# Six slots of exponentials in place of four in the second pass of a two-layer attention kernel

## The chip, the cores and the metric

The kernel runs on all 8 cores of one Trainium2 chip; each core has its own engines and its own on-chip memory. TensorE multiplies matrices, ScalarE (ACT in the profile) applies exponentials and copies, VectorE (DVE) adds and reduces, GpSimd (POOL) does side work and issues the adding DMAs, and SyncE (SP) issues the other DMAs. The metric is the device time of the slowest core, in microseconds. No core waits for another one: each reads its own input and writes its own part of the output.

## The reference

Two attention layers, one after the other, on an input of 2 images with 64 channels and 96 x 96 positions (9216 positions an image):

```python
# layer 0, per image; xf is (64, 9216), inner width 32
g, theta, phi = Wg @ xf + bg, Wt @ xf + bt, Wp @ xf + bp
scores = theta.T @ phi                       # (9216, 9216)
att = softmax(scores, axis=-1)
x = Wo @ (att @ g.T).T + bo + xf
# layer 1, on that x; q and k have 8 channels, v has 64
attn = softmax(q.T @ k, axis=-2)             # (9216, 9216)
x = v @ attn.T + x
```

## The kernel before, in words

Four cores share an image. Each computes the whole of layer 0 for its image, and in layer 1 the 2304 positions that are its own. Everything stays on chip between the layers. The kernel has four stages.

**Pass one** (lines 410 to 461, 651 to 677, 813 to 823) finds the greatest score of each of the 9216 positions. TensorE makes scores from `th` and `psd`, ScalarE and VectorE reduce them. `psd` is a tensor of 128 partitions x 9216 columns which only this pass reads as such. The negated maxima become two more rows of `th`.

**Pass two** (lines 472 to 537, 698 to 716, 836 to 850, 1020 to 1033) makes the exponentials and multiplies them with `g`. The 9216 columns are taken in three thirds of 3072, and in each third a loop runs over the 72 tiles of 128 positions of `ph`. One turn of it is called a pair here, because it holds two units of 1536 columns; there are 3 x 72 = 216 pairs, numbered from 0. For each pair:

- TensorE makes 3072 columns of scores in six matmuls (`scores0`, line 478) into six of the eight banks of PSUM, two banks a time, for the next pair, and then multiplies the exponentials of this pair with the tile of `g` (`products0`, line 487), summed up over the third in the last two banks.
- ScalarE takes the exponential of two banks a time (line 713), three instructions a pair, and writes it into `p0`. `p0` has four slots of one unit each, that is, two pairs.
- VectorE adds the exponentials, unit by unit, to running sums `psum_p` (line 850): all four quarters of a unit, or three where a DMA adds the fourth.
- GpSimd issues that DMA (line 1029), which adds the last quarter of one unit of each pair, apart from the first and the last two pairs of a third, to one of two running sums that lie in the first 768 columns of `psd` (`q3_sums`). It is issued when the exponentials of the unit are there, and after the DMA two pairs before has landed.

ScalarE may overwrite a slot when its products, its sum and its DMA are done (`slot_free`, line 690): with four slots the exponentials of pair p wait for all that reads pair p-2. At the end of a third, TensorE adds up the running sums over the partitions (`column_sums`, lines 499 and 501), ScalarE copies the products and the sums out (lines 682 and 688), and VectorE inverts the sums (line 831) and scales the products (line 834), in the middle of the next third.

**The change** between the layers (lines 539 to 585, `CHANGE`) projects back and makes q, k and v of layer 1. q lies in the first 32 partitions of `psd` from here on. The other partitions of it must be zero: SyncE writes zeros into partitions 32 to 95 of 768 columns each, eleven times during pass two (`zero_rows`, line 368; partitions 96 to 127 are zero since the start), and into partitions 32 to 127 of the first 768 columns after the last column sums. Then it moves q and k in (line 364) as they become ready, in the order of its queue. The first scores of layer 1 wait for all of these zeros (`q_zero`) and for the first moves (`q_in`).

**Layer 1** (lines 563 to 630, 750 to 773, 863) takes 72 tiles of nine chunks: scores by TensorE, their maximum by VectorE, exponentials by ScalarE, products by TensorE.

The order of instructions on each engine is the order in which the code is written; semaphores tie the engines together.

Of the kernel before, what the change touches and what calls it, by code (L numbers as in the profile page):

```python
# [11 lines left out]
F32 = mybir.dt.float32  # L12
# [29 lines left out]
def attention_kernel(nc, x, wpack, out):  # L42
# [21 lines left out]
    UW = 3 * BANK  # L64
    THIRDS = N // (2 * UW)
    QW = UW // 4
    ZW = 2 * QW
    P_SLOTS = 4
    TT = T // THIRDS
    B_UNITS = THIRDS * T * 2  # L70
    assert THIRDS * 2 * UW == N

    X1 = H // QW
    X_SETS = X1 // 4
    X_SET = H // X_SETS
# [69 lines left out]
    with ctx:  # L145
        def sb(name, shape, dt=F32, stack=ctx):
            return stack.enter_context(nc.sbuf_tensor(name, shape, dt))
# [9 lines left out]
        warm_exp = sb("warm_exp", [128, 1])  # L157
        x_sb = sb("x_sb", [128, H])
        th = sb("th", [K, N], F32R)
        psd = sb("psd", [K, N], F32R)  # L160
        with ExitStack() as l0:
            ph = sb("ph", [K, N], F32R, l0)
            gT = sb("gT", [128, T * D], F32, l0)
            part = sb("part", [128, T, AU], F32, l0)
            negmax = sb("negmax", [128, T], F32, l0)
            nmh = sb("nmh", [128, T], F32R, l0)
            nml = sb("nml", [128, T], F32, l0)
            nmT = sb("nmT", [TT, THIRDS, 2, 128], F32R, l0)
            with ExitStack() as pass_a:
                absd = sb("absd", [128, AU, 2, BANK], F32, pass_a)  # L170
                raw = sb("raw", [P3, 2 * (CH - 2) + RAW, BANK], F32, pass_a)
                phi_raw = sb("phi_raw", [P3, BANK], F32, pass_a)
            with ExitStack() as pass_b:
                p0 = sb("p0", [128, P_SLOTS, UW], F32, pass_b)
                psum_p = sb("psum_p", [128, 2, 2, 4, QW], F32, pass_b)
                z_sb = sb("z_sb", [128, 2, QW], F32, pass_b)
                yn = sb("yn", [128, 2 * THIRDS, QW], F32, pass_b)
# [131 lines left out]

            return sum(by_dma(k) for k in range(g % 2, g + 1, 2))  # L310

        def q3_sums(u):
            return psd[:, u * QW:(u + 1) * QW].bitcast(F32)

        def exps_of(g):
            return 3 * (g // 2) + 2 + g % 2
# [21 lines left out]
        @block.sync  # L338
        def _(sp):
            sp.dma_start(w[:, 0:W_FIRST], wpack[:, 0:W_FIRST]).then_inc(w_in, 16)  # L340
            for k in range(PARTS):
                sp.dma_start(x_sb[:, k * PW:(k + 1) * PW], x[:, k * PW:(k + 1) * PW]).then_inc(x_in[k], 16)
            sp.dma_start(w[:, W_FIRST:W_COLS], wpack[:, W_FIRST:W_COLS]).then_inc(w_rest_in, 16)
            sp.wait_ge(warm_zero, 1)
            for rest in (th, psd):
                sp.dma_start(rest[P3:K, :].bitcast(F32).rearrange("p (a n) -> p a n", n=128),
                             warm[P3:K, :].unsqueeze(1).broadcast_to((K - P3, N // 128, 128))).then_inc(rest_zero, 16)


            for third in range(THIRDS):  # L350
                if third < THIRDS - 1:
                    sp.wait_ge(d_read, RING.index(("maxima", third)) + 1)
                else:
                    sp.wait_ge(nm_copied, 1)
                for k in range(2):
                    sp.dma_start(th[P3 + k:P3 + k + 1, third * TT * 128:(third + 1) * TT * 128].bitcast(F32)
                                 .rearrange("a (t n) -> a t n", n=128),
                                 nmT[:, third, k, :].bitcast(F32)).then_inc(nm_in[third], 16)

            def move(dst, group, at, end):
                h = group % 2
                return sp.dma_start(dst[0:D, h * H + at:h * H + end].bitcast(F32),
                                    qk[D * group:D * group + D, at:end].bitcast(F32))

            def zero_rows(k, first, last):
                return sp.dma_start(psd[first:last, k * ZW:(k + 1) * ZW].bitcast(F32).rearrange("p (a n) -> p a n", n=128),
                                    warm[0:last - first, :].unsqueeze(1).broadcast_to((last - first, ZW // 128, 128)))

            for k in range(1, N // ZW):
                sp.wait_ge(p_summed, 32 * k)
                zero_rows(k, D, P3).then_inc(q_zero, 16)
            sp.wait_ge(z_mm, THIRDS)
            zero_rows(0, D, K).then_inc(q_zero, 16)
            for k in range(X_SETS):
                sp.wait_ge(qk_done, 4 * (k + 1))
                move(psd, 0, k * X_SET, (k + 1) * X_SET).then_inc(q_in[k], 16)
                move(psd, 1, k * X_SET, (k + 1) * X_SET).then_inc(q_in[k], 16)
# [12 lines left out]

        @block.tensor
        def _(pe):
# [87 lines left out]
            def products0(g):  # L482
                i = g % (2 * T)
                t = i // 2
                for q in range(4):

                    mm = nc.tensor.matmul(ps[D * q:D * q + D, 6 + g % 2, 0:QW], gT[:, t * D:(t + 1) * D],  # L487
                                          p0[:, g % P_SLOTS, q * QW:(q + 1) * QW],
                                          start=(i < 2), stop=False, skip_group_check=True)
                mm.then_inc(p_used, 1)  # L490

            def column_sums(third):

                pe.wait_ge(p_summed, (third + 1) * 2 * T)
                pe.wait_ge(y_copied, third + 1)
                for u in range(2):
                    pe.wait_ge(q3_added[u], 16 * dma_sums((third + 1) * 2 * T - 2 + u))
                    for q in range(4):
                        mm = nc.tensor.matmul(ps[D * q:D * q + D, 6 + u, 0:QW], ones[:, :], psum_p[:, third % 2, u, q, :],
                                              start=True, stop=(q < 3), skip_group_check=True)  # L500
                    mm = nc.tensor.matmul(ps[3 * D:4 * D, 6 + u, 0:QW], ones[:, :], q3_sums(u),
                                          start=False, stop=True, skip_group_check=True)
                mm.then_inc(z_mm, 1)

# [58 lines left out]
            def scores1(r):  # L563
                _, t, j = SLOTS[r]
                if t == 0 and j in (0, 3, 6):
                    pe.wait_ge(q_in[j // 3], 16 * (3 if j == 0 else 2))
                if t == 0 and j == 0:
                    pe.wait_ge(q_zero, 16 * (N // ZW))
                for c in range(2):
                    at = CHUNKS[j][c] * BANK  # L570
                    mm = nc.tensor.matmul(buffer(r)[:, c, :], th[:, t * 128:(t + 1) * 128], psd[:, at:at + BANK],  # L571
                                          start=True, stop=True)
                mm.then_inc(t_mm, 1)

# [58 lines left out]
        def _(act):  # L633
# [61 lines left out]
                    if by_dma(g):  # L695
                        act.wait_ge(q3_added[g % 2], 16 * dma_sums(g))

            p_pairs = p0[:, :, :].rearrange("p s n -> p (s n)")
            for e in range(3 * B_UNITS // 2):
                pair, j = divmod(e, 3)  # L700
                third, t = divmod(pair, T)
# [10 lines left out]
                at = pair * 2 % P_SLOTS * UW + j * 2 * BANK  # L712
                nc.scalar.activation(p_pairs[:, at:at + 2 * BANK], ps[:, 2 * j:2 * j + 2, :].rearrange("p a n -> p (a n)"),  # L713
                                     ACT.Exp).then_inc(p_exp, 1)
            products_out(THIRDS - 1)
            sums_out(THIRDS - 1)
# [62 lines left out]
        def _(dve):  # L779
# [56 lines left out]
            for g in range(B_UNITS):  # L836
# [5 lines left out]
                mine = p0[:, g % P_SLOTS, 0:n * QW].rearrange("p (q n) -> p q n", q=n)  # L842
# [113 lines left out]
        def _(pool):  # L956
# [63 lines left out]
            for g in range(B_UNITS):  # L1020
                if by_dma(g):
# [5 lines left out]
                    source = p0[:, g % P_SLOTS, 3 * QW:4 * QW]  # L1027
                    if i // 2 > 2:
                        nc.gpsimd.dma_start(q3_sums(g % 2), source, accum_op=ALU.add).then_inc(q3_added[g % 2], 16)  # L1029
                    else:  # L1030
                        if third:
                            pool.wait_ge(z_mm, third)
                        nc.gpsimd.dma_start(q3_sums(g % 2), source).then_inc(q3_added[g % 2], 16)

            def weigh_v(i):
                tiles = GROUPS[i]
# [100 lines left out]
```

## Time and profile before

| | |
|---|---|
| time, median of 3 runs | 1897.11 us (1895.75 to 1910.96) |
| the profiled execution | 1907.05 us |
| its span on the slowest core (core 7) | 1905.3 us |
| spans of the eight cores | 1891.0 to 1905.3 us |
| busy on core 7 | TensorE 93%, VectorE 95%, ScalarE 91%, GpSimd 20% |
| pass two on core 7 | exponentials from 424.78 us on, the last three from 1096.85 us on |

The times are those of the slowest core. The profiled execution is one execution, read on its slowest core unless another is named; its time is its span and 1.8 us around it. Busy shares are averages over the four stages, which have different limits, so that a stage is read from its own rows. A wait in the profile is named after what ended it.

### The profile page before, as it was taken

Reading aid. Unit: us, or ns where it says so; the run is one execution under the profiler, and the core shown is the slowest. Engines: PE = TensorE matmul, PEld = TensorE weight load, DVE = VectorE, ACT = ScalarE, POOL = GpSimd, SP = SyncE. Lnnn points to the kernel's source line nnn. Section 1 sums busy time; section 2 is a strip of 40 time slices with the busy share of each in tenths; the row PEclk is TensorE's granted clock in tenths of the full one; section 3 lists DMA queues with packets and bytes.
Section 4 is the critical chain, followed back from the end, with each engine's and each line's share of the span. In section 5 each row is a group of like instructions: output and inputs, shape, how many; then the busy total and the mean of one; then the engine's idle time right before and its main releaser. Section 6 shows DMA issues by size and latency. Waiting matters only on the chain.

```text
span 1905.3 us, 26017 instructions; the slowest of 8 cores (1891.0 to 1905.3 us)
## 1 busy us (share of the span) xinstructions
PE 1764.4 (93%) x9314; PEld 894.5 (47%) x9314; DVE 1816.0 (95%) x1946; ACT 1734.7 (91%) x2410; POOL 376.8 (20%) x485
## 2 busy tenths in 40 slices
PE   9999999999999999999999988788888888888888
PEld 6777766664444444444444443333333333333333
DVE  6899999999999999999999989999999999999998
ACT  7888888889998899998998969999999999999997
POOL 3372221002222222221222211000001000000010
PEclk8888999999999999999999998999999999999999
DMA  5000000003444244442443320000000000000000
GB/s 111 1 1 1 1 1 2 1 1 62 69 71 67 52 66 69 70 68 49 72 71 63 64 60 0 1 1 1 1 1 1 1 1 1 1 0 1 1 1 13
DMA packets 41754, 53.12 MB, mean 28 GB/s; under 512 B 3976, under 2 KB 39512, under 8 KB 41560
## 3 DMA queue, kind: packets, MB, share of 16 engines
q0 software_dynamic: 29328, 40.71, 13.0%
q1 hardware_dynamic: 12296, 10.75, 2.7%
q8 instruction: 73, 1.20, 0.3%
q14 instruction: 57, 0.47, 0.1%
HBM read 2.90 MB, written 0.59 MB: 2 GB/s over the span
## 4 chain that ended last, share of the span: by engine, by line
PE 54%; ACT 27%; issue 9%; DVE 8%; DMA 2%; POOL 0%; ACTq 0%; POOLq 0%; DVEq 0%
PE ps L415 18%; ACT ps L772 18%; PE ps L478 15%; PE ps L487 13%; DVE negm L863 5%; ACT p_third L772 4%; PE ps L571 2%; ACT p_late L772 2%; ACT p L713 2%; PE ps L460 2%; DMA psd<-p 2%; ACT p_early L772 1%; PE ps L593 1%; DVE absd L819 1%; PE ps L615 1%
## 5 line engine op out<-in xcount | busy, mean ns | idle before, releaser
L863 DVE TENSOR_REDUCE negm<-ps 128x1 f32<-128x1024 f32 x648 | 739.9, 1215 | 15.3 <-PE ps L571 14.7
L713 ACT ACTIVATE p<-ps 128x1024 f32<-128x1024 f32 x648 | 615.9, 1027 | 57.6 <-PE ps L478 34.4
L850 DVE TENSOR_TENSOR psum_p<-p,psum_p 128x1536 f32<-128x1536 f32 (+1 forms) x426 | 637.6, 1558 | 21.0 <-ACT p L713 20.7
L571 PE MATMUL ps<-psd,th 128*128 128x512 f32 x1296 | 480.0, 453 | 117.5 <-ACT ps L772 66.0
L772 ACT ACTIVATE ps<-ps,negm 128x1024 f32<-128x1024 f32 x432 | 470.2, 1088 | 4.6 <-DVE negm L863 4.0
L819 DVE CUSTOM_DVE_ANT_1 absd<-ps,absd 128x920 f32<-128x920 f32 (+1 forms) x360 | 380.3, 1115 | 29.3 <-PE ps L415 26.9
L415 PE MATMUL ps<-psd,th 128*128 128x460 f32 (+3 forms) x1440 | 388.5, 416 | 2.7 <-DVE part L819 1.7
L571 PEld LDWEIGHTS ps<-psd,th 128*128 128x128 f32 x1296 | 196.8, 191 | 382.7 <-ACT ps L772 228.8
L478 PE MATMUL ps<-th,ph 98*128 98x512 f32 x1296 | 368.5, 416 | 8.4 <-ACT p L713 6.3
L658 ACT ACTIVATE absd<-ps 128x920 f32<-128x920 f32 (+1 forms) x360 | 329.3, 940 | 29.6 <-PE ps L415 15.4
L487 PE MATMUL ps<-p,gT 128*32 128x384 f32 x3456 | 323.7, 492 | 2.5 <-ACT z_sb L688 1.8
L415 PEld LDWEIGHTS ps<-psd,th 128*128 128x128 f32 (+1 forms) x1440 | 262.5, 201 | 123.4 <-DVE part L819 59.3
L478 PEld LDWEIGHTS ps<-th,ph 98*128 98x128 f32 x1296 | 224.5, 188 | 193.8 <-ACT p L713 152.5
L1029 POOL DMA_DIRECT2D psd<-p x201 | 172.7, 860 | 452.8 <-ACT p L713 436.3
L487 PEld LDWEIGHTS ps<-p,gT 128*32 128x32 f32 x3456 | 90.0, 109 | 164.6 <-issue 160.0
L1070 POOL COPY p_extra<-p_third 128x256 f32<-128x256 f32 x72 | 28.8, 400 | 511.9 <-ACT p_third L772 511.9
L593 PE MATMUL ps<-p_late,vw 128*64 128x256 f32 x768 | 127.2, 412 | 3.0 <-DVE vw L924 3.0
L772 ACT ACTIVATE p_late<-ps,negm 128x1024 f32<-128x1024 f32 x96 | 106.9, 1114 | 12.0 <-POOL scaled L1017 10.5
L772 ACT ACTIVATE p_third<-ps,negm 128x1024 f32<-128x1024 f32 x72 | 80.3, 1116 | 4.1 <-DVE negm L863 3.9
L772 ACT ACTIVATION_READ_ACCUMULATOR ps<-ps,negm 128x1 f32 x432 | 83.5, 193 | 0.0
L593 PEld LDWEIGHTS ps<-p_late,vw 128*64 128x64 f32 x768 | 38.9, 137 | 73.8 <-issue 69.7
L593 PE MATMUL ps<-p_early,vw 128*64 128x256 f32 x384 | 63.3, 409 | 0.0
(98 smaller groups left out, 628.0 us busy)
## 6 DMA issues: line engine op xcount, KB each, us to landing
psd<-p POOLq DMA_DIRECT2D x207, 192.0 KB, 3.0
x_sb<-x SPq DMA_DIRECT2D x9, 256.0 KB, 6.7
psd<-warm SPq DMA_DIRECT2D x11, 192.0 KB, 2.9
th<-warm SPq DMA_DIRECT2D x1, 1152.0 KB, 14.2
psd<-warm SPq DMA_DIRECT2D x1, 1152.0 KB, 19.5
psd<-qk SPq DMA_DIRECT2D x6, 192.0 KB, 3.0
th<-qk SPq DMA_DIRECT2D x1, 576.0 KB, 6.9
out<-x_sb SPq DMA_DIRECT2D x2, 256.0 KB, 2.1
```

What stands on the lines that cost most here:

```text
L415: mm = nc.tensor.matmul(banks[:, c, 0:AW[u]], th[0:rows, t * 128:(t + 1) * 128], psd[0:rows, k * H + col:k * H + col + AW[u]], start=True, ...
L478: mm = nc.tensor.matmul(ps[:, b, :], ph[0:P3 + 2, t * 128:(t + 1) * 128], th[0:P3 + 2, at:at + BANK], start=True, stop=True)
L487: mm = nc.tensor.matmul(ps[D * q:D * q + D, 6 + g % 2, 0:QW], gT[:, t * D:(t + 1) * D], p0[:, g % P_SLOTS, q * QW:(q + 1) * QW], start=(i ...
L571: mm = nc.tensor.matmul(buffer(r)[:, c, :], th[:, t * 128:(t + 1) * 128], psd[:, at:at + BANK], start=True, stop=True)
L593: mm = nc.tensor.matmul(ps[C * h:C * h + C, 6 + k, c * PW1:(c + 1) * PW1], vw[:, t % KEPT, h, :], p1(t)[:, h, k * BANK + c * PW1:k * BANK ...
L658: nc.scalar.activation(absd[:, k % AU, :, 0:AW[u]], banks[:, :, 0:AW[u]], ACT.Abs).then_inc(d_read, 1)
L713: nc.scalar.activation(p_pairs[:, at:at + 2 * BANK], ps[:, 2 * j:2 * j + 2, :].rearrange("p a n -> p (a n)"), ACT.Exp).then_inc(p_exp, 1)
L772: nc.scalar.activation(to, scores, ACT.Exp, bias=negm[:, s, n, j:j + 1], accum_out=ssum[:, s, n, j:j + 1]).then_inc(t_exp, 1)
L819: nc.vector.tensor_tensor_reduce(out=d, in0=ps[:, 4 * (g % 2):4 * (g % 2) + 2, 0:AW[u]], in1=d, scale=1.0, scalar=-3.0e38, op0=ALU.add, op ...
L850: nc.vector.tensor_tensor(total, mine, total, ALU.add).then_inc(p_summed, 1)
L863: nc.vector.tensor_reduce(negm[:, s, n, j:j + 1], buffer(r).rearrange("p a n -> p (a n)"), AX.X, ALU.max, negate=True).then_inc(t_max, 1)
L1029: nc.gpsimd.dma_start(q3_sums(g % 2), source, accum_op=ALU.add).then_inc(q3_added[g % 2], 16)
```

## The change

`p0` gets a third pair, so that the exponentials of pair p wait for all that reads pair p-3. There is no new memory for it: when pass one is over, `psd` is given up, and the same memory holds `q3` (768 columns, the running sums of the DMAs, where they were before) and behind it `p0_more` (3072 columns, the third pair; pairs 0, 3, 6 and so on lie there). The remaining 5376 columns are zeroed during pass two, in 14 pieces of 384 columns and 96 partitions. The 3072 columns of `p0_more` can be zeroed only when the last pair in them, pair 213 of 0 to 215, has been read by all; the first 768 columns, as before, after the last column sums. After pass two the memory is called `qs` and holds q, as `psd` did.

```diff
-    ZW = 2 * QW
-    P_SLOTS = 4
+    P_SLOTS, P_PAIRS = 6, 3
+    FREED = 2 * QW + 2 * UW
+    ZERO_EACH = 28
+    ZEROS = (N - FREED) // QW + 2
...
-        psd = sb("psd", [K, N], F32R)
+        with ExitStack() as pass_a:
+            psd = sb("psd", [K, N], F32R, pass_a)
+        with ExitStack() as pass_b:
+            q3 = sb("q3", [128, 2, QW], F32, pass_b)
+            p0_more = sb("p0_more", [128, 2 * UW], F32, pass_b)
+        qs = sb("qs", [K, N], F32R)
...
-                p0 = sb("p0", [128, P_SLOTS, UW], F32, pass_b)
+                p0 = sb("p0", [128, P_PAIRS - 1, 2 * UW], F32, pass_b)
...
-        def q3_sums(u):
-            return psd[:, u * QW:(u + 1) * QW].bitcast(F32)
+        def p_pair(pair):
+            k = pair % P_PAIRS
+            return p0[:, k - 1, :] if k else p0_more[:, :]
+
+        def p_of(g):
+            return p_pair(g // 2)[:, g % 2 * UW:(g % 2 + 1) * UW]
...
-            for k in range(1, N // ZW):
-                sp.wait_ge(p_summed, 32 * k)
-                zero_rows(k, D, P3).then_inc(q_zero, 16)
+            for k, at in enumerate(range(FREED, N, QW)):
+                sp.wait_ge(p_summed, ZERO_EACH * (k + 1))
+                zero_rows(at, at + QW).then_inc(q_zero, 16)
+            g = 2 * (B_UNITS // 2 - P_PAIRS) + 1
+            sp.wait_ge(p_used, g + 1)
+            sp.wait_ge(p_summed, g + 1)
+            for u in range(2):
+                sp.wait_ge(q3_added[u], 16 * dma_sums(g - 1 + u))
+            zero_rows(2 * QW, FREED).then_inc(q_zero, 16)
             sp.wait_ge(z_mm, THIRDS)
-            zero_rows(0, D, K).then_inc(q_zero, 16)
+            zero_rows(0, 2 * QW).then_inc(q_zero, 16)
...
-                    pe.wait_ge(q_zero, 16 * (N // ZW))
+                    pe.wait_ge(q_zero, 16 * ZEROS)
...
                 if j < 2:
                     slot_free(2 * pair + j - P_SLOTS)
```

In the products, the sums and the DMAs, `p0[:, g % P_SLOTS, ...]` becomes `p_of(g)[:, ...]`, and `q3_sums(u)` becomes `q3[:, u, :]`. The order on TensorE, ScalarE, VectorE and GpSimd stays as it was. Only SyncE's queue gets other instructions. It stood so at the end of pass two (`warm` is a tile of zeros):

```order
L368 DMA psd<-warm 64x6x128 [waits p_summed] x11
L368 DMA psd<-warm 96x6x128 [waits z_mm]
L364 DMA psd<-qk 32x1536 [waits qk_done]
L364 DMA psd<-qk 32x1536
L364 DMA th<-qk 32x1536
```

And in the changed kernel the same place on SyncE's queue is this:

```order
L380 DMA qs<-warm 96x3x128 [waits p_summed] x14
L380 DMA qs<-warm 96x24x128 [waits q3_added0,q3_added1,p_summed,p_used]
L380 DMA qs<-warm 96x6x128 [waits z_mm]
L376 DMA qs<-qk 32x1536 [waits qk_done]
L376 DMA qs<-qk 32x1536
```

Eleven pieces of 192 KB have become fourteen of 144 KB, and one of 1152 KB now stands ahead of the one of 288 KB and of the moves of q.

## Rows read from the trace of the kernel before

**Rows 1.** Time line of ScalarE, core 7: start, us, instruction, count, [idle before <-releaser].

```profile
424.78 2.85 ACT L713 ACTIVATE p<-ps 128x1024 f32<-128x1024 f32 x3 [3.86 <-PE ps L478]
...
486.88 2.86 ACT L713 ACTIVATE p<-ps 128x1024 f32<-128x1024 f32 x3 [0.17 <-PE ps L478]
...
526.14 2.85 ACT L713 ACTIVATE p<-ps 128x1024 f32<-128x1024 f32 x3 [0.16 <-PE ps L478]
...
585.30 5.61 ACT L713 ACTIVATE p<-ps 128x1024 f32<-128x1024 f32 x6 [1.44 <-DMA psd<-p]
...
647.09 2.85 ACT L713 ACTIVATE p<-ps 128x1024 f32<-128x1024 f32 x3 [0.16 <-PE ps L478]
...
656.81 2.85 ACT L713 ACTIVATE p<-ps 128x1024 f32<-128x1024 f32 x3 [1.33 <-PE ps L478]
...
662.84 2.85 ACT L713 ACTIVATE p<-ps 128x1024 f32<-128x1024 f32 x3 [0.16 <-PE ps L478]
667.69 1.02 ACT L713 ACTIVATE p<-ps 128x1024 f32<-128x1024 f32 x1 [2.00 <-DVE psum_p L850]
...
679.91 2.86 ACT L713 ACTIVATE p<-ps 128x1024 f32<-128x1024 f32 x3 [0.17 <-PE ps L478]
...
1096.85 2.86 ACT L713 ACTIVATE p<-ps 128x1024 f32<-128x1024 f32 x3 [0.17 <-PE ps L478]
```

**Rows 2.** Time line of TensorE's matmuls, core 7, one turn of the loop.

```profile
493.73 1.50 PE L487 MATMUL ps<-p,gT 128*32 128x384 f32 x16
495.16 1.67 PE L478 MATMUL ps<-th,ph 98*128 98x512 f32 x6
496.76 1.50 PE L487 MATMUL ps<-p,gT 128*32 128x384 f32 x16
```

**Rows 3.** Time line of VectorE, core 7, behind the two inversions of the second third.

```profile
665.83 50.02 DVE L850 TENSOR_TENSOR psum_p<-p,psum_p 128x1536 f32<-128x1536 f32 x34
717.07 17.85 DVE L850 TENSOR_TENSOR psum_p<-p,psum_p 128x1152 f32<-128x1152 f32 x12 [1.23 <-ACT p L713]
```

**Rows 4.** Waits, core 7: waiter <- releaser: us in total, times, longest.

```profile
ACT p L713 <- DMA psd<-p: 18.1, 18, 1.7
...
ACT p L713 <- DVE psum_p L850: 4.6, 4, 2.0
```

**Rows 5.** Time line of ScalarE, core 0: first and last pair of pass two.

```profile
411.20 2.85 ACT L713 ACTIVATE p<-ps 128x1024 f32<-128x1024 f32 x3 [3.88 <-PE ps L478]
...
1085.26 2.85 ACT L713 ACTIVATE p<-ps 128x1024 f32<-128x1024 f32 x3 [0.16 <-PE ps L478]
```

**Rows 6.** DMA issues of the page: KB each, median us from issue to landing.

```profile
psd<-warm SPq DMA_DIRECT2D x11, 192.0 KB, 2.9
...
psd<-warm SPq DMA_DIRECT2D x1, 1152.0 KB, 19.5
...
psd<-warm SPq DMA_DIRECT2D x1, 288.0 KB, 3.3
```

**Rows 7.** Time line of SyncE's queue around the change, core 7.

```profile
1107.11 0.64 SPq L368 DMA_DIRECT2D psd<-warm  x1
1116.30 1.72 SPq L364 DMA_DIRECT2D psd<-qk  x2
```

**Rows 8.** Time line of TensorE's matmuls, core 7: the first scores of layer 1.

```profile
1124.85 0.92 PE L571 MATMUL ps<-psd,th 128*128 128x512 f32 x2
```

**Rows 9.** Groups by line, shapes apart: column sums from `psum_p` (L499) and from `psd` (L501).

```profile
L499 PE MATMUL ps<-psum_p,ones 128*32 128x384 f32 x48 | 6.4, 492 | 0.0
...
L501 PE MATMUL ps<-psd,ones 128*32 128x384 f32 x12 | 4.8, 486 | 0.0
```

**Rows 10.** Stretches, core 7: busy us of PE, PEld, DVE, ACT, POOL; granted clock; DMA share, GB/s.

```profile
10.00:206.00 196.00, 194.93 (x711) 140.44 (x710) 170.39 (x321) 166.00 (x191) 88.67 (x83) 0.81 0.10 18
426.00:640.00 214.00, 212.42 (x1522) 101.13 (x1520) 206.00 (x139) 197.93 (x210) 58.02 (x68) 0.99 0.41 67
```

**Rows 11.** The cores: span and mean granted clock of TensorE on core 0.

```profile
core 0: 1891.0 us, clock 0.994
```

More of the change, by code:

```diff
@@ L66, in attention_kernel @@
     QW = UW // 4
-    ZW = 2 * QW
-    P_SLOTS = 4
+    P_SLOTS, P_PAIRS = 6, 3
+    FREED = 2 * QW + 2 * UW
+    assert (N - FREED) % QW == 0
     TT = T // THIRDS
@@ L365, in move, with zero_rows @@
                                     qk[D * group:D * group + D, at:end].bitcast(F32))
-            def zero_rows(k, first, last):
-                return sp.dma_start(psd[first:last, k * ZW:(k + 1) * ZW].bitcast(F32).rearrange("p (a n) -> p a n", n=128),
-                                    warm[0:last - first, :].unsqueeze(1).broadcast_to((last - first, ZW // 128, 128)))
-            for k in range(1, N // ZW):
-                sp.wait_ge(p_summed, 32 * k)
-                zero_rows(k, D, P3).then_inc(q_zero, 16)
+            def zero_rows(at, end):
+                return sp.dma_start(qs[D:K, at:end].bitcast(F32).rearrange("p (a n) -> p a n", n=128),
+                                    warm[0:K - D, :].unsqueeze(1).broadcast_to((K - D, (end - at) // 128, 128)))
+            for k, at in enumerate(range(FREED, N, QW)):
[7 more added lines that the diff above has]
+            zero_rows(2 * QW, FREED).then_inc(q_zero, 16)
             sp.wait_ge(z_mm, THIRDS)
-            zero_rows(0, D, K).then_inc(q_zero, 16)
+            zero_rows(0, 2 * QW).then_inc(q_zero, 16)
             for k in range(X_SETS):
                 sp.wait_ge(qk_done, 4 * (k + 1))
-                move(psd, 0, k * X_SET, (k + 1) * X_SET).then_inc(q_in[k], 16)
-                move(psd, 1, k * X_SET, (k + 1) * X_SET).then_inc(q_in[k], 16)
+                move(qs, 0, k * X_SET, (k + 1) * X_SET).then_inc(q_in[k], 16)
+                move(qs, 1, k * X_SET, (k + 1) * X_SET).then_inc(q_in[k], 16)
                 if k == 0:
@@ L487, in products0 @@
                     mm = nc.tensor.matmul(ps[D * q:D * q + D, 6 + g % 2, 0:QW], gT[:, t * D:(t + 1) * D],
-                                          p0[:, g % P_SLOTS, q * QW:(q + 1) * QW],
+                                          p_of(g)[:, q * QW:(q + 1) * QW],
                                           start=(i < 2), stop=False, skip_group_check=True)
@@ L500, in column_sums @@
                                               start=True, stop=(q < 3), skip_group_check=True)
-                    mm = nc.tensor.matmul(ps[3 * D:4 * D, 6 + u, 0:QW], ones[:, :], q3_sums(u),
+                    mm = nc.tensor.matmul(ps[3 * D:4 * D, 6 + u, 0:QW], ones[:, :], q3[:, u, :],
                                           start=False, stop=True, skip_group_check=True)
@@ L567, in scores1 @@
                 if t == 0 and j == 0:
-                    pe.wait_ge(q_zero, 16 * (N // ZW))
+                    pe.wait_ge(q_zero, 16 * ZEROS)
                 for c in range(2):
                     at = CHUNKS[j][c] * BANK
-                    mm = nc.tensor.matmul(buffer(r)[:, c, :], th[:, t * 128:(t + 1) * 128], psd[:, at:at + BANK],
+                    mm = nc.tensor.matmul(buffer(r)[:, c, :], th[:, t * 128:(t + 1) * 128], qs[:, at:at + BANK],
                                           start=True, stop=True)
@@ L696, in slot_free @@
                         act.wait_ge(q3_added[g % 2], 16 * dma_sums(g))
-            p_pairs = p0[:, :, :].rearrange("p s n -> p (s n)")
             for e in range(3 * B_UNITS // 2):
@@ L711, in _ @@
                     slot_free(2 * pair + j - P_SLOTS)
-                at = pair * 2 % P_SLOTS * UW + j * 2 * BANK
-                nc.scalar.activation(p_pairs[:, at:at + 2 * BANK], ps[:, 2 * j:2 * j + 2, :].rearrange("p a n -> p (a n)"),
+                nc.scalar.activation(p_pair(pair)[:, j * 2 * BANK:(j + 1) * 2 * BANK], ps[:, 2 * j:2 * j + 2, :].rearrange("p a n -> p (a n)"),
                                      ACT.Exp).then_inc(p_exp, 1)
@@ L841, in _ @@
                 n = 3 if by_dma(g) else 4
-                mine = p0[:, g % P_SLOTS, 0:n * QW].rearrange("p (q n) -> p q n", q=n)
+                mine = p_of(g)[:, 0:n * QW].rearrange("p (q n) -> p q n", q=n)
                 total = psum_p[:, third % 2, g % 2, 0:n, :]
@@ L1026, in _ @@
                         pool.wait_ge(q3_added[g % 2], 16 * (n - 1))
-                    source = p0[:, g % P_SLOTS, 3 * QW:4 * QW]
+                    source = p_of(g)[:, 3 * QW:4 * QW]
                     if i // 2 > 2:
-                        nc.gpsimd.dma_start(q3_sums(g % 2), source, accum_op=ALU.add).then_inc(q3_added[g % 2], 16)
+                        nc.gpsimd.dma_start(q3[:, g % 2, :], source, accum_op=ALU.add).then_inc(q3_added[g % 2], 16)
                     else:
@@ L1032, in _ @@
                             pool.wait_ge(z_mm, third)
-                        nc.gpsimd.dma_start(q3_sums(g % 2), source).then_inc(q3_added[g % 2], 16)
+                        nc.gpsimd.dma_start(q3[:, g % 2, :], source).then_inc(q3_added[g % 2], 16)
             def weigh_v(i):
```

## The prediction, made before the changed kernel ran

> **What bounds the kernel now.** The page gives three engines over 90% busy in the whole span, so it does not say which of them sets the time. The change acts in pass two, and that is read in the time line of ScalarE [rows 1], because each pair of the pass shows there as one row of three exponentials. The reader is to see three things in it.
>
> First the undisturbed turn: from 486.88 to 526.14 us there are 13 pairs, 39.26 / 13 = 3.020 us each. In such a turn ScalarE works 2.85 us and waits 0.17 us for TensorE. TensorE has no gap: products start at 493.73, scores at 495.16, the next products at 496.76 [rows 2], 3.03 us for the turn. VectorE, in a stretch in which it is behind and has its input ready, adds 34 units, 17 pairs, in 50.02 us [rows 3], 2.94 us a pair. So the bound of the pass is TensorE at 3.02 us a pair, with VectorE only 0.08 us and ScalarE 0.17 us below it.
>
> Second, what the pass takes beyond that. From pair 0 to pair 215 it is 1096.85 - 424.78 = 672.07 us; 215 x 3.020 = 649.3 us; 22.8 us are over. At the end of a third, from pair 72 (647.09) to pair 74 (656.81), two pairs take 9.72 us, 3.68 more than two turns. That is the column sums, in the order of TensorE's own program, and no slot plays a part in it; two such ends are 7.4 us. What is left, 15.4 us, is waiting for slots.
>
> Third, what those waits look like. Behind the two inversions of VectorE, from 662.84 (pair 76) to 679.91 (pair 81), five pairs take 17.07 us, 1.97 over five turns; the row of 667.69 says that ScalarE waited 2.00 us for a sum. This comes once in the second and once in the third third: 3.9 us. The other 11.5 us are late adding DMAs. The row of 585.30 is one: pair 52 waits 1.44 us for the DMA of pair 50. The list of waits has 18.1 us in 18 waits for these DMAs, the longest 1.7 us, and 4.6 us in 4 for sums [rows 4]. Not all of the 18.1 is lost, since TensorE has run ahead by then: after 585.30 six exponentials come in 5.61 us, 2.80 a pair, without a gap.
>
> **The change part by part.** *Six slots.* The exponentials of pair p now wait for pair p-3, one turn, 3.02 us, later than before. The longest wait for a DMA (1.7 us) and the wait for a sum (2.00 us) are both shorter, so both kinds should go. What is late next? VectorE behind the inversions starts the sums of pair 75 at 665.83 [rows 3], when pair 76 has been on ScalarE since 662.84: about 4 us behind. The first of them is done 1.5 us later, at 667.3. With four slots pair 77, due at 665.86, waits for that. With six it is pair 78, due at 668.88, and 1.5 us are to spare. VectorE then keeps its 4 us of arrears and works them off at 0.08 us a pair, in 50 pairs; to the end of the third there are 68, so that the column sums find it level and the wait does not come back there. The adding DMAs are chained: each waits for the one two pairs before, 6.04 us earlier. The one of pair p-2 goes out at the earliest 1.9 us after that pair's exponentials begin (two of the three must be done), and pair p, due 6.04 us after them, waited at most 1.7 us for it; so it lands within 6.04 + 1.7 - 1.9 = 5.8 us of its issue, and the next in the chain is not held up. The gain is the 15.4 us, less some tenths at the first pairs, where ScalarE waits for TensorE: 15 us on core 7. The same sum on core 0 [rows 5]: 1085.26 - 411.20 = 674.06, less 649.3 and 7.4, is 17.4 us.
>
> *The third pair's memory.* The same instructions read and write it, at another place. Column sums read 384 columns out of this memory in 486 ns and out of `psum_p` in 492 ns [rows 9], so I take 0. If it were slower, products have no cover, TensorE being the bound: 72 pairs x 1.50 us, 10.8 us for each 10%; the nearest row excludes that.
>
> *Zeros during the pass.* Fourteen pieces of 144 KB, 2016 KB, in place of eleven of 192 KB, 2112 KB. They share the DMA engines with the adding DMAs and can make one late each. With six slots a delay of up to 3 us is covered; with that cover gone, three more waits of at most 1.7 us would cost 5 us. I take 0.
>
> *The zeros at the end.* The 1152 KB can go out when pair 213 has been read. Its exponentials start two turns before 1096.85, at 1090.81, and end 2.85 us later; sums and DMA follow some 3 us behind, so it goes out at about 1097. No row has this transfer. From below: 192 KB took 2.9 us and 288 KB 3.3 us [rows 6], 0.4 us for 96 KB, hence 3.3 + 9 x 0.4 = 6.9 us. From above: 19.5 us, which 1152 KB took at the start of the kernel, behind another transfer and into 32 partitions only. I take 6.9, from the rows with the same 512-byte pattern over many partitions: it lands at 1104, before the last column sums let the 288 KB go at 1107.11 [rows 7], and those land at 1110.4. The first scores of layer 1 start at 1124.85 [rows 8]: 14 us to spare. At 19.5 us the big piece lands at 1116.5 and the small one at about 1120, still 5 us early; the moves of q, issued from 1116.30 on, would come up to 3.5 us later, and that would reach the first scores by at most 1 us. Cost 0, upper end 1 us. Behind SyncE's new wait stand the 288 KB and the moves, and both are released later than it.
>
> **Sum.** Profiled execution: 1907.05 - 15 = 1892 us. The median shown, 1897.11, lies 10 us lower. Core 7 had a granted clock of 0.81 from 10 to 206 us [rows 10] and reached pass two 13.6 us after core 0 (424.78 against 411.20), whose mean clock is 0.994 and whose span is 1891.0 us [rows 11]. So another core may be the slowest in other executions, with a gain between 15 and 17.4. I take 16: 1897.1 - 16 = **1881 us**, 0.85% less.
>
> **The rivals.** *VectorE is the next bound.* If it does not keep to 2.94 us with its input ahead, the 4 us of arrears are still there at the end of the third and TensorE pays for them at the column sums. The 3.9 us come back and 11.5 to 13 are left: about 1885 us. For it: VectorE is 206.00 of 214 us busy [rows 10]. Against it: 17 pairs in 50.02 us. Chance 0.09.
>
> *The late DMAs stay.* If delays add up from one DMA to the next, or the finer zeros meet more of them, only the wait behind the inversions goes: 1897.1 - 4 = 1893 us; so the change would not do most of what it says. For it: each running sum is a chain of DMAs that wait for one another, and the DMA share is 0.41 in the pass. Against it: no wait over 1.7 us in 18. Chance 0.10.
>
> *The clock falls in the denser pass.* With fewer gaps TensorE, at 212.42 of 214 us already, has no rest, and a granted clock of 0.81 as in pass one would come in pass two. TensorE is the bound, so a turn would take 3.02 / 0.81 = 3.7 us, 0.23 us for each us of the old pass (the core that had it in pass one lost 13.6 us in 196, 0.07). From 65 us at that clock on the gain is eaten up; 200 us would give 1881 + 46 = 1927 us, slower than before. For it: cores of one chip differ in this already. Against it: 0.99 in the pass, all but the whole 2.4 GHz, at a busy share that leaves little to be made denser. Chance 0.04. The Trainium skill, TensorE: Matmul & The Clock Gate, section Seeing it yourself, has a rule that speaks for this rival: a limiter takes a whole die to 13/16 of the clock, and keeps it there, once three of its cores run dense matmuls. By that rule pass two would be at 0.81 already; this case's row has 0.99, so the trace agrees with it in the value of the step and not in the condition.
>
> **How the numbers follow.** The forecast has 0.72 and its own range is 1878 to 1884 (15 to 17.4 us, some us for the executions). The two that save less have 0.19, the clock 0.04. The last 0.05 is a gain of over 19 us, where the slowest core has lost more to DMAs than the two cores shown. A range of 1876 to 1890 us takes in the forecast, the VectorE case and half of the rest. About 1% is what a measurement of this kernel can tell from no change, and 1% is 19 us: faster by more takes the upper end of the forecast, 0.13 of its 0.72, and the last case, 0.18 in all; slower has the clock, 0.04; within 1% is 0.78.
>
> **What would show it.** Right: ScalarE's waits for DMAs and for sums in pass two gone, turns of 3.02 us right through the late DMAs and the inversions, about 657 us from pair 0 to pair 215, each third's end still 3.7 us, VectorE without a gap for some 50 pairs behind the inversions, the 1152 KB landed before 1110 us less the gain. Wrong: waits of ScalarE for the DMAs again, a wait of TensorE at the column sums longer than before, a turn over 3.02 us in every third pair, a first score of layer 1 that waits for zeros, or a granted clock under 0.99 in the pass.

## The result, and the profile after

The changed kernel took 1878.2 us (median), the kernel before 1896.4 us beside it: a ratio of 0.9873 [0.9827, 0.992]; the two medians alone give 0.9904. Five more rounds gave 1878.68 against 1897.57 us, 0.9902 [0.9888, 0.9917]: 18.9 us, 1.0%. Executions in which one die ran over 1% longer than the other, at a lower clock, are left out of the ratios and of the averages below. The profiled execution took 1878.28 us; its cores span 1872.4 to 1876.5 us, and the rows below are of the slowest one, core 6.

First the time line of ScalarE in pass two, which answers to [rows 1] (start, us, instruction, count, [idle before <-releaser]).

```profile
412.06 2.85 ACT L729 ACTIVATE p_more<-ps 128x1024 f32<-128x1024 f32 x3 [3.88 <-PE ps L496]
...
571.10 2.85 ACT L729 ACTIVATE p<-ps 128x1024 f32<-128x1024 f32 x3 [0.17 <-PE ps L496]
...
631.50 2.86 ACT L729 ACTIVATE p_more<-ps 128x1024 f32<-128x1024 f32 x3 [0.17 <-PE ps L496]
...
641.23 2.85 ACT L729 ACTIVATE p<-ps 128x1024 f32<-128x1024 f32 x3 [1.34 <-PE ps L496]
...
650.28 2.85 ACT L729 ACTIVATE p<-ps 128x1024 f32<-128x1024 f32 x3 [0.16 <-PE ps L496]
...
662.36 2.86 ACT L729 ACTIVATE p_more<-ps 128x1024 f32<-128x1024 f32 x3 [0.16 <-PE ps L496]
...
1070.73 2.85 ACT L729 ACTIVATE p<-ps 128x1024 f32<-128x1024 f32 x3 [0.16 <-PE ps L496]
```

571.10 is pair 52, which waited 1.44 us for a DMA before; now it waits 0.17 us, for TensorE, as every pair does. 650.28 is pair 77, which waited 2.00 us for a sum; from pair 74 (641.23) to pair 81 (662.36) seven pairs take 21.13 us, seven turns. The third's end, pair 72 (631.50) to pair 74, still takes 3.69 us over two turns. From pair 0 to pair 215 the pass takes 658.67 us on this core and 656.4 to 656.9 on the seven others; 649.3 for the turns and 7.4 for two ends are 656.7. The 2 us more of core 6 lie at its start: pair 2 begins at 420.10, 8.04 us behind pair 0, where it is 6.20 us on core 0. From 411 to 420 us core 6 had a granted clock of 0.62 (the second of the stretches below).

The waits of ScalarE for what pass two makes are now these two rows only; the two of [rows 4], 18.1 us for DMAs and 4.6 us for sums, have no counterpart.

```profile
ACT p L729 <- PE ps L496: 27.6, 141, 2.2
ACT p_more L729 <- PE ps L496: 15.5, 72, 3.9
```

The time line of VectorE behind the inversions answers to [rows 3]:

```profile
647.19 2.55 DVE L847 RECIPROCAL z_sb<-z_sb 128x384 f32<-128x384 f32 x1
649.77 0.56 DVE L850 TENSOR_TENSOR yn<-yn,z_sb 128x384 f32<-128x384 f32 x1
650.25 3.02 DVE L866 TENSOR_TENSOR psum_p<-p_more,psum_p 128x1536 f32<-128x1536 f32 x2
653.19 5.96 DVE L866 TENSOR_TENSOR psum_p<-p,psum_p 128x1152 f32<-128x1152 f32 x4
...
785.38 5.95 DVE L866 TENSOR_TENSOR psum_p<-p,psum_p 128x1536 f32<-128x1536 f32 x4
791.26 3.01 DVE L866 TENSOR_TENSOR psum_p<-p_more,psum_p 128x1536 f32<-128x1536 f32 x2
794.20 6.05 DVE L866 TENSOR_TENSOR psum_p<-p,psum_p 128x1152 f32<-128x1152 f32 x4
...
803.26 6.05 DVE L866 TENSOR_TENSOR psum_p<-p,psum_p 128x1536 f32<-128x1536 f32 x4
```

Three pairs start 8.81 us apart (650.25 to 659.06, 785.38 to 794.20), 2.94 us each, up to 794.20, which is 49 pairs; from there they start 9.06 us apart (794.20 to 803.26), TensorE's 3.02. So VectorE works its arrears off in 49 pairs and then keeps step. The third pair's memory (`p_more`) is read at the same pace as `p0`.

The zeros and the moves: DMA issues (KB each, us to landing), SyncE's queue, and the first scores of layer 1 on TensorE, against [rows 6 to 8].

```profile
qs<-warm SPq DMA_DIRECT2D x14, 144.0 KB, 2.4
...
qs<-warm SPq DMA_DIRECT2D x1, 1152.0 KB, 7.8
...
qs<-warm SPq DMA_DIRECT2D x1, 288.0 KB, 3.1
```

```profile
1070.91 10.67 SPq L380 DMA_DIRECT2D qs<-warm  x2
```

```profile
1098.73 0.92 PE L589 MATMUL ps<-qs,th 128*128 128x512 f32 x2
```

The 1152 KB go out 0.2 us behind the start of pair 215 and land at about 1079, before the 288 KB are issued; the first scores begin 28.0 us after pair 215, as before (1124.85 - 1096.85).

Stretches of core 6 (busy us of PE, PEld, DVE, ACT, POOL; granted clock; DMA share, GB/s), against [rows 10]: pass one, the start of pass two, and the middle of it.

```profile
10.00:206.00 196.00, 194.67 (x763) 126.98 (x761) 183.31 (x344) 172.62 (x206) 90.54 (x85) 1.00 0.10 17
411.00:420.00 9.00, 8.71 (x33) 4.31 (x34) 5.75 (x9) 5.81 (x7) 0.74 (x1) 0.62 0.07 24
426.00:640.00 214.00, 213.10 (x1555) 102.91 (x1557) 211.78 (x142) 201.29 (x212) 57.65 (x67) 1.00 0.40 66
```

In the middle TensorE and VectorE are both 99% busy, at the whole clock.

### The profile page after: what moved, and what is told of

The parts are those of the page before. It is cut to its first block, busy times and chain, and to the rows that moved or that the text cites. A ratio compares the mean times of both kernels' runs of the same rounds, so it can differ in the third digit from the quotient of the medians.

```text
span 1876.5 us, 26020 instructions; the slowest of 8 cores (1872.4 to 1876.5 us)
## 1 busy us (share of the span) xinstructions
PE 1742.3 (93%) x9314; PEld 874.4 (47%) x9314; DVE 1815.5 (97%) x1946; ACT 1730.5 (92%) x2410; POOL 377.0 (20%) x485
## 3 DMA queue, kind: packets, MB, share of 16 engines
q0 software_dynamic: 29328, 40.71, 13.2%
## 4 chain that ended last, share of the span: by engine, by line
PE 60%; ACT 26%; DVE 7%; issue 7%; POOL 0%; ACTq 0%; DVEq 0%; POOLq 0%
PE ps L496 18%; ACT ps L788 18%; PE ps L433 17%; PE ps L505 16%; DVE negm L879 5%; ACT p_third L788 4%; PE ps L589 2%; ACT p_late L788 2%; PE ps L478 2%; ACT p_early L788 1%; PE ps L611 1%; DVE absd L835 1%; PE ps L633 1%; PE ps L469 0%; PE ps L517 0%
## 5 line engine op out<-in xcount | busy, mean ns | idle before, releaser
L879 DVE TENSOR_REDUCE negm<-ps 128x1 f32<-128x1024 f32 x648 | 740.0, 1215 | 15.1 <-PE ps L589 14.5
L589 PE MATMUL ps<-qs,th 128*128 128x512 f32 x1296 | 480.2, 453 | 117.3 <-ACT ps L788 65.9
L866 DVE TENSOR_TENSOR psum_p<-p,psum_p 128x1536 f32<-128x1536 f32 (+1 forms) x288 | 434.5, 1557 | 5.5 <-ACT p L729 5.5
L729 ACT ACTIVATE p<-ps 128x1024 f32<-128x1024 f32 x432 | 411.4, 1025 | 25.3 <-PE ps L496 25.3
L835 DVE CUSTOM_DVE_ANT_1 absd<-ps,absd 128x920 f32<-128x920 f32 (+1 forms) x360 | 380.2, 1114 | 16.0 <-PE ps L433 13.8
L589 PEld LDWEIGHTS ps<-qs,th 128*128 128x128 f32 x1296 | 196.7, 191 | 382.6 <-ACT ps L788 228.4
L729 ACT ACTIVATE p_more<-ps 128x1024 f32<-128x1024 f32 x216 | 205.6, 1025 | 15.5 <-PE ps L496 15.5
L505 PE MATMUL ps<-p,gT 128*32 128x384 f32 x2304 | 215.9, 492 | 0.7 <-ACT p L729 0.7
L866 DVE TENSOR_TENSOR psum_p<-p_more,psum_p 128x1536 f32<-128x1536 f32 (+1 forms) x138 | 208.3, 1548 | 0.0
L1045 POOL DMA_DIRECT2D q<-p x132 | 113.5, 860 | 286.0 <-ACT p L729 282.2
L505 PE MATMUL ps<-p_more,gT 128*32 128x384 f32 x1152 | 107.8, 492 | 1.8 <-ACT z_sb L706 1.8
L1045 POOL DMA_DIRECT2D q<-p_more x69 | 59.3, 860 | 151.9 <-ACT p_more L729 147.4
```

The costliest lines, as they stand in the source:

```text
L729: nc.scalar.activation(p_pair(pair)[:, j * 2 * BANK:(j + 1) * 2 * BANK], ps[:, 2 * j:2 * j + 2, :].rearrange("p a n -> p (a n)"), ACT.Exp) ...
L835: nc.vector.tensor_tensor_reduce(out=d, in0=ps[:, 4 * (g % 2):4 * (g % 2) + 2, 0:AW[u]], in1=d, scale=1.0, scalar=-3.0e38, op0=ALU.add, op ...
L866: nc.vector.tensor_tensor(total, mine, total, ALU.add).then_inc(p_summed, 1)
L879: nc.vector.tensor_reduce(negm[:, s, n, j:j + 1], buffer(r).rearrange("p a n -> p (a n)"), AX.X, ALU.max, negate=True).then_inc(t_max, 1)
L1045: nc.gpsimd.dma_start(q3[:, g % 2, :], source, accum_op=ALU.add).then_inc(q3_added[g % 2], 16)
```

## The experiments

*excess* below is the time from pair 0 to pair 215 less 656.7 us, the turns and the two ends. In the profiled execution of the kernel before it is 17.4, 17.7, 18.0, 18.1, 17.9, 16.6, 15.1 and 15.4 us on cores 0 to 7, in that of the changed kernel -0.3 to 0.2 on seven cores and 2.0 on core 6.

**e1_again**: the changed kernel as it is, five rounds.

> The changed kernel as it is, timed again beside the kernel before. Theory S (only the waits for slots went, 15.1 to 18.1 us on the eight cores of the trace of before, so that the slowest undisturbed core gains 17 to 18 us): ratio 0.990 to 0.991, pass two 656.9 us from pair 0 to pair 215 on every core. Rival C (the first ratio of 0.987 is the change's own, by something outside pass two): ratio again 0.987 or less, and the rest of the span shorter than before too.

Measured: 1878.68 us, 0.9902 [0.9888, 0.9917]; pass two 656.4 to 656.9 us on seven cores, 658.6 on one. The gain is there again, at the bound of 1%.

**e2_wait4**: the changed kernel with its memory and its zeros, in which ScalarE waits as with four slots.

```diff
-                    slot_free(2 * pair + j - P_SLOTS)
+                    slot_free(2 * pair + j - 4)
```

> The changed kernel with its memory and its zeros, but the exponentials wait as with four slots (for pair p-2). Theory S: all of the gain goes, ratio 0.998 to 1.002, pass two 671 to 675 us, waits for the adding DMAs some 18 us again. Rival M (the place of the third pair and the finer zeros bring the gain, or cost part of it): ratio 0.990 to 0.995 if they bring it, above 1.002 if they cost.

Measured: 1894.98 us, 0.9994 [0.9983, 1.0005]; excess 10.3 to 18.1, mean 13.8. ScalarE's waits on core 6:

```profile
ACT p L729 <- DMA q<-p: 6.3, 6, 1.5
...
ACT p L729 <- DMA q<-p_more: 5.6, 5, 1.4
...
ACT p L729 <- DVE psum_p L866: 4.6, 4, 2.0
```

Both kinds of wait are back and the gain is gone: it comes from waiting a turn later, and not from where the memory or the zeros lie. The mean excess stays 3.2 us below the 17.0 of the kernel before; the finer zeros may be the reason (see e5), but the time does not tell this from nothing.

**e3_dma4** and **e4_sum4** split the slack. In the first, ScalarE waits for the DMAs of pair p-2 and for all else of pair p-3; in the second, for the sums of pair p-2.

```diff
 def slot_free(g):                       # e3
-                    if by_dma(g):
-                        act.wait_ge(q3_added[g % 2], 16 * dma_sums(g))
+                for k in (g, g + 2):
+                    if k >= 0 and by_dma(k):
+                        act.wait_ge(q3_added[k % 2], 16 * dma_sums(k))
```

```diff
 def slot_free(g):                       # e4
-                    act.wait_ge(p_summed, g + 1)
+                if g + 2 >= 0:
+                    act.wait_ge(p_summed, g + 3)
```

> Six slots for products and sums, four for the adding DMAs. Theory S with my split of the gain (11.5 us late DMAs, 3.9 us inversions): the DMA waits come back and the wait behind the inversions stays away, pass two 656.9 + 11.5 = 668 us (up to 671 on cores that lost more), ratio 0.996 to 0.999. Rival V (the sums of VectorE are what six slots relieve, and the waits put down to DMAs are theirs): pass two 657 to 661 us, ratio 0.990 to 0.992.

> Six slots for products and adding DMAs, four for the sums. Theory S with the same split: only the wait of about 2 us behind the inversions comes back in the second and third third, pass two 656.9 + 3.9 = 661 us, ratio 0.992 to 0.993. Rival V: pass two 668 to 673 us, ratio 0.997 to 1.000.

Measured for the DMAs: 1886.01 and 1886.85 us, 0.9944 [0.9927, 0.9962], excess 7.4 to 10.2 us. For the sums: 1886.04 us, 0.994 [0.9927, 0.9954], excess 5.2 to 5.6 on seven cores and 9.0 on one. So the sums cost more than the 3.9 us that I had for them, and the DMAs, beside the changed kernel's zeros, less than the 11.5. Why the sums cost more is seen on core 0 of e4, where the same wait stands in two thirds. ScalarE, second third, then third:

```profile
644.25 2.85 ACT L731 ACTIVATE p<-ps 128x1024 f32<-128x1024 f32 x3 [0.17 <-PE ps L496]
649.15 1.02 ACT L731 ACTIVATE p<-ps 128x1024 f32<-128x1024 f32 x1 [2.05 <-DVE psum_p L868]
...
652.19 3.10 ACT L731 ACTIVATE p_more<-ps 128x1024 f32<-128x1024 f32 x3
656.78 2.85 ACT L731 ACTIVATE p<-ps 128x1024 f32<-128x1024 f32 x3 [1.49 <-PE ps L496]
...
868.82 2.85 ACT L731 ACTIVATE p<-ps 128x1024 f32<-128x1024 f32 x3 [0.17 <-PE ps L496]
873.73 1.02 ACT L731 ACTIVATE p<-ps 128x1024 f32<-128x1024 f32 x1 [2.06 <-DVE psum_p L868]
...
876.77 3.11 ACT L731 ACTIVATE p_more<-ps 128x1024 f32<-128x1024 f32 x3
879.80 5.95 ACT L731 ACTIVATE p<-ps 128x1024 f32<-128x1024 f32 x6
```

and four us of each, behind the wait, in the stretches of that core (columns as above):

```profile
652.00:656.00 4.00, 3.82 (x20) 1.07 (x20) 4.00 (x3) 3.16 (x4) 1.70 (x2) 0.61 0.30 49
876.00:880.00 4.00, 3.79 (x24) 1.76 (x25) 4.00 (x4) 3.87 (x5) 1.59 (x2) 1.00 0.30 49
```

ScalarE waits about 2.05 us both times, and TensorE stands still for part of it (busy 1.88 of the 3.00 us from 649 to 652, and 1.87 of the 3.00 us from 873.5 to 876.5). Behind the first, TensorE's granted clock falls (0.61 over these four us; 0.5, or 1.2 GHz, is the lower level), the 16 matmuls of one turn's products take 2.79 us in place of 1.50, and ScalarE waits 1.49 us more for scores: three pairs start 12.53 us apart (644.25 to 656.78) in place of 9.06, 3.5 lost. Behind the second the clock stays whole, and 868.82 to 879.80 is 10.98 us, 1.9 lost. All sixteen such places of e4, two on each core, are of these two kinds: nine lose 3.5 us, with the clock at its lower level behind the wait, and seven 1.9 us, with the whole clock. The kernel before has the same on its core 0:

```profile
653.25 1.02 ACT L713 ACTIVATE p<-ps 128x1024 f32<-128x1024 f32 x1 [2.00 <-DVE psum_p L850]
654.57 4.82 ACT L713 ACTIVATE p<-ps 128x1024 f32<-128x1024 f32 x5 [0.30 <-DVE psum_p L850]
661.00 2.85 ACT L713 ACTIVATE p<-ps 128x1024 f32<-128x1024 f32 x3 [1.61 <-PE ps L478]
```

while on its core 7, which I had read [rows 1], the clock was 1.00 from 667 to 672 us.

**e5_four_zeros_late**: the kernel before, with its eleven pieces of zeros sent only when pass two is almost over.

```diff
+            sp.wait_ge(p_summed, B_UNITS - 4)
             for k in range(1, N // ZW):
-                sp.wait_ge(p_summed, 32 * k)
                 zero_rows(k, D, P3).then_inc(q_zero, 16)
```

> The kernel before (four slots), with none of its eleven zero pieces during pass two: all go out when pair 213 has been added up. It tells what makes the adding DMAs late. Theory Z (the zero pieces do): the DMA waits all but go, 15 to 18 us over the plain turns become 4 to 7.5 (inversions alone), ratio 0.993 to 0.995. Theory R (something else does, such as the 16 KB packets of the instruction queue about every 18 us): 10 to 13 us of waits stay over the plain turns, with inversions 13 to 16, ratio 0.998 to 1.000.

Measured: 1893.52 us, 0.9986 [0.9968, 1.0004]; excess 10.4 to 15.2, mean 13.2 in place of 17.0. ScalarE on core 7 waits 9 times for a DMA, 18 times before [rows 4]:

```profile
ACT p L713 <- DMA psd<-p: 10.5, 9, 1.4
```

The kernel before sends a piece of zeros every sixteen pairs (in turns 16, 32, 48 and so on). Of its late pairs those two turns behind such a piece (34, 50, 82, 114, 130, 162, 178, each on some of the cores) are gone on all cores. So zeros made some of the DMAs late, 3.8 us on average over the cores; the time itself does not tell this from nothing. The others stay.

**e9_shift** asks what makes those others late. In the kernel before most of them come six pairs apart: 52, 58, 64, 70, then 86, 92, 98, 104 and 184, 190, 196, 202. Each of these twelve is late on 4 to 8 of the eight cores, also where the pass starts 13.6 us earlier (pair 58 waits at 589.63 us on core 0, at 604.30 on core 7). So it is something in the program. This row of the page, alike in both kernels, has packets, MB and their share:

```profile
q8 instruction: 73, 1.20, 0.3%
```

73 packets of 16 KB bring in instructions. The 9314 matmuls and 9314 weight loads are 18628, 255 for each of 73 packets; a pair has 44 of them, so that one would come every 5.8 pairs. The Trainium skill, Runtime: NRT & Kernel Launch, section Instruction fetch mechanics, says that an engine's instructions are refilled in blocks of 16 KiB, 256 instructions; the trace agrees, with 255. In the experiment 22 matmuls more stand ahead in TensorE's program. Each shows as two, with a weight load for each, so that these are 88 instructions, as many as two turns have (the kernel before, then e9):

```profile
1.06 4.76 PE L398 MATMUL ps<-warm 128*128 128x128 f32 x24 [1.06 <-DVE warm L780]
```

```profile
1.06 10.69 PE L398 MATMUL ps<-warm 128*128 128x128 f32 x68 [1.06 <-DVE warm L780]
```

```diff
-            for _ in range(12):
+            for _ in range(34):
                 nc.tensor.matmul(ps[:, 7, 0:128], warm[:, :], warm[:, :], start=True, stop=True)
```

> The kernel before (four slots) with 22 more warm-up matmuls at its start, 88 more instructions on TensorE, as many as two turns of pass two have. It tells whether the packets of the instruction queue make the adding DMAs late. Theory R: TensorE's blocks of instructions end two pairs earlier, so the late pairs that came six apart (52, 58, 64, 70; 86, 92, 98, 104; 184, 190, 196, 202) all come two pairs earlier (50, 56, 62, 68; 84, 90, 96, 102; 182, 188, 194, 200), and those behind zero pieces, sixteen apart (18, 34, 50, 114, 130, 178), stay. Rival Q (something that goes with the pairs, such as GpSimd's own queue of descriptors): all late pairs stay where they were. The time itself some us longer at the start.

Measured in one execution. Its time, 1918.54 us, is set by other cores and is not used; the rows are of core 7 (span 1893.5 us). The kernel before, then this one:

```profile
585.30 5.61 ACT L713 ACTIVATE p<-ps 128x1024 f32<-128x1024 f32 x6 [1.44 <-DMA psd<-p]
604.30 5.61 ACT L713 ACTIVATE p<-ps 128x1024 f32<-128x1024 f32 x6 [1.34 <-DMA psd<-p]
622.83 5.60 ACT L713 ACTIVATE p<-ps 128x1024 f32<-128x1024 f32 x6 [0.85 <-DMA psd<-p]
```

```profile
569.66 5.61 ACT L713 ACTIVATE p<-ps 128x1024 f32<-128x1024 f32 x6 [1.18 <-DMA psd<-p]
588.52 5.61 ACT L713 ACTIVATE p<-ps 128x1024 f32<-128x1024 f32 x6 [1.17 <-DMA psd<-p]
607.53 5.61 ACT L713 ACTIVATE p<-ps 128x1024 f32<-128x1024 f32 x6 [1.33 <-DMA psd<-p]
```

These are pairs 52, 58, 64 before and 50, 56, 62 here: two pairs earlier, as many as 88 instructions make. The whole series moved so, to 50, 56, 62, 68; 84, 90, 96, 102; 182, 188, 194, 200, each late on 3 to 8 cores, while those of the zeros (34, 82, 114, 130, 162, 178) stayed. Pairs 64 and 66, and 190, are late as well, by 0.4 to 0.5 us, behind 62 and 188. Matmuls that run before pass one move late DMAs in pass two: so these go with TensorE's instruction stream.

The trace has the packets themselves. Here are the 3 us ahead of pair 52 in the kernel before, and ahead of pair 62 in e9 (core 7; packets, MB, share of 16 engines):

```profile
q8 instruction: 1, 0.02, 1.9%
```

```profile
q8 instruction: 1, 0.02, 1.9%
```

That is some 0.9 us of one of the 16 DMA engines. In e5, where no zeros are in the way, ScalarE waits for a late DMA 84 times on the eight cores. In 76 of them a packet of this queue starts in the turn before, though only 37 of them start in the 216 turns; the other eight are pair 119, once on each core, and stay unexplained. Most packets make no DMA late, and no row shows on which engine a packet meets the DMA.

**e6_zeros_end**: all zeros in one DMA of 3456 KB behind the last column sums, none during the pass.

```diff
-            for k, at in enumerate(range(FREED, N, QW)):
...
-            zero_rows(2 * QW, FREED).then_inc(q_zero, 16)
             sp.wait_ge(z_mm, THIRDS)
-            zero_rows(0, 2 * QW).then_inc(q_zero, 16)
+            zero_rows(0, N).then_inc(q_zero, 16)
...
-                    pe.wait_ge(q_zero, 16 * ZEROS)
+                    pe.wait_ge(q_zero, 16)
```

> The changed kernel with all 9216 columns zeroed in one transfer of 3456 KB after the last column sums. It measures the cover of the zeros at the end. By my sum: at 0.5 us for each 96 KB it takes 3.3 + 33 x 0.5 = 20 us against 17.7 us from there to the first scores of layer 1, and the moves of q come behind it: the first scores 3 to 6 us later than now, ratio against the changed kernel 1.0015 to 1.003, so 0.992 to 0.994 against the kernel before; pass two unchanged at 657 us. Rival (the zeros have no part in the end at any size): 28.0 us from pair 215 to the first scores as now, ratio 0.990.

Measured: 1888.7 us, 0.9959 [0.9944, 0.9975]; pass two 656.4 to 656.8 us on seven cores and 658.7 on core 1, but 35.3 to 36.4 us from pair 215 to the first scores in place of 28.0. Core 1, its DMA issue, SyncE's queue, and the wait of TensorE:

```profile
qs<-warm SPq DMA_DIRECT2D x1, 3456.0 KB, 24.6
```

```profile
1081.06 0.67 SPq L380 DMA_DIRECT2D qs<-warm  x1
1090.24 9.57 SPq L376 DMA_DIRECT2D qs<-qk  x2
```

```profile
PE ps L580 <- DMA th<-qk: 7.9, 1, 7.9
```

The zeros take 24.6 us, where 20 were expected, and land at 1105.7; the moves, issued 9 us behind them, come after, and the first scores wait for a move. The cover at the end exists and is finite: 3456 KB cost 7 to 8 us of it, the changed kernel's 1152 and 288 KB cost none.

**e8_small_packets**: the fourteen pieces in packets of 64 bytes in place of 512, so that each keeps the DMA engines longer.

```diff
-                zero_rows(at, at + QW).then_inc(q_zero, 16)
+                zero_rows(at, at + QW, 16).then_inc(q_zero, 16)
```

> The changed kernel with the fourteen zero pieces of pass two in packets of 64 bytes in place of 512, 2304 a piece in place of 288, so that each is in the way of two or three adding DMAs for some 5 to 8 us. Theory S (six slots cover a DMA that is 3 us later than four slots allow): no or few waits of ScalarE for DMAs, pass two 657 to 660 us. Rival (delays add up along the chain of adding DMAs): waits of 1 to 3 us at most of the fourteen pieces, pass two 665 us or more.

Measured: 1878.41 us, 0.9904 [0.9883, 0.9925], the changed kernel's ratio; pass two 656.4 to 656.8 us. A piece took 4.9 us, twice as long; on core 5 an adding DMA waited 3.1 us for the one before it in its chain, and ScalarE waited for none:

```profile
qs<-warm SPq DMA_DIRECT2D x14, 144.0 KB, 4.9
```

```profile
POOL q L1045 <- DMA q<-p: 3.1, 1, 3.1
```

**e7_scores_ahead** goes for what is left over the turns, the thirds' ends: TensorE makes two of the next pair's three score groups ahead of its wait for ScalarE's copy of the sums.

```diff
+                    if third and t == 1 and j < 2:
+                        continue
...
                     column_sums(third - 1)
+                    for j in range(2):
+                        pe.wait_ge(p_exp, 3 * (pair + 1) + j + 1)
+                        scores0(pair + 2, j)
                     pe.wait_ge(z_copied, third)
```

> The changed kernel with a new order on TensorE at the two ends of a third: four of the six score matmuls of pair 74 (and 146) are made while TensorE waits for the copy of the column sums. TensorE waits 0.9 us there now. If it is the only bound of the pass: 0.8 to 0.9 us less at each of the two, pass two 655.1 us, ratio to the changed kernel 0.999, so 0.989 to 0.990 against the kernel before. Rival (ScalarE or VectorE takes the time up, because the exponentials of pair 73 stand behind the copy): no change.

Measured: 1877.54 us, 0.9899 [0.9882, 0.9917]; pass two 654.8 to 655.3 us on seven cores, some 1.5 less, and 657.1 on one. A third's end costs 2.23 us in place of 3.69, but 0.7 is given back behind it. It is not slower than the changed kernel, and the ratios do not tell the two apart; both beat the kernel before.

## Why the prediction was right, and where it was wrong

**The bound and the place**: borne out. Turns stay at 3.02 us, both kinds of waits are gone, each end still costs 3.69 us, and pass two takes 656.7 us, as forecast ("about 657"). e2 shows that the slack alone does it.

**The sum is the step that failed**: "I take 16", and with it the likeliest class, within 1%. The mechanism was right, and 1878.2 us still lies at the edge of the forecast's own range, 1878 to 1884; the size of the gain was too small, in two places.

The first is the term "3.9 us" for the inversions. It is read on core 7, where each wait cost 1.97 us; in e4, where it comes back alone, the excess is 5.2 to 5.6 us on seven cores and 9.0 on one (2 us of these at the start of the pass, as on core 6 of the changed kernel), because behind the wait TensorE's clock may fall, for another 1.6 us. The trace of the kernel before has it too: its eight cores lost 3.9 to 7.1 us behind the inversions, and core 7 is one of three that had no such fall there. Core 0's 17.4 us held 7.1 of this; the prediction used it as an upper end only. The term "11.5" for late DMAs was about right, with 10.3 to 14.0 us for the rest of the excess on the eight cores. It held what the coarser zeros of the kernel before made, 3.8 us on average (e5); with the finer ones 7.4 to 10.2 us are left (e3), and both kinds of wait together come to 13.8 (e2).

The second is the step from a core to the slowest of eight: "with a gain between 15 and 17.4". The losses differ from core to core and execution to execution, and the metric takes the largest. In the 27 executions of the kernel before beside e1 and e5 the median core spans 1891.5 us on average and the slowest 1895.3; in the 7 of the changed kernel (first result and e1) it is 1874.7 and 1876.5. So the median core gains 16.8 us and the slowest 18.8: taking irregular waits out also takes out 2 us of spread. The prediction took cores 0 and 7 as the ends; cores 2 to 4 had 17.9 to 18.1 us, and core 7 was one of two that had spent part of pass one at 0.81.

**The covers**: right. VectorE worked off its arrears in 49 pairs, 50 forecast; the second end cost no more than the first. The 1152 KB took 7.8 us where 6.9 was estimated, and lay under 20 us of other work; e6 shows that 3456 KB are too much for it. The finer zeros cost nothing, even at twice their time (e8).

**The rivals.** VectorE as the next bound and late DMAs that stay are refuted by the rows above. The clock did not fall in the denser pass: 1.00 at 213.10 of 214 us. By the rule of the Trainium skill that the prediction weighs (TensorE: Matmul & The Clock Gate, Seeing it yourself), pass two would run at 13/16 on a die; the profiled execution of the changed kernel has no such stretch on any core, so it does not bear the rule out for this program. "Larger gain", with 0.05, had the right reason, the slowest core; the gain of 18 to 19 us lies between the forecast's upper end, 17.4, and that case.

**Open**: e1's interval reaches from 0.83 to 1.12%, so whether the gain is over 1% is not settled. The 0.9873 of the first runs was not repeated; the runs of the kernel before that it is taken against reach up to 1910.96 us. Why TensorE's clock falls behind one 2 us wait and not behind the next is open too.

## What to carry to other kernels

Irregular short waits are worth more than their sum on one core: read them on all cores, because the metric takes the core with the most, and buffers that cover the longest wait remove the spread too. A wait of ScalarE that TensorE shares can cost nearly twice its length when TensorE's clock falls behind it, so look at the granted clock right behind each stall. And memory that is lent to a pass must be cleaned later: price that against the slack up to its first reader, with what queues behind it.

## What the runs showed of the hardware

- Instruction packets of 16 KB, one for each 255 instructions of TensorE, go with adding DMAs of GpSimd that come 0.5 to 1.7 us too late, every six pairs (18 us); 88 instructions more ahead of the pass moved them by two pairs (e9).
- A wait of 2.05 us of ScalarE, in which TensorE was idle for 1.1 of 3.0 us, was followed by a granted clock of 0.61 over four us in one third, and by 1.00 in the next (e4, core 0).
- Zeros written on chip in packets of 512 bytes took 2.4 us for 144 KB, 7.8 for 1152 KB and 24.6 for 3456 KB, and in packets of 64 bytes 4.9 us for 144 KB.
